# An attention and mixture-of-experts kernel: when GpSimd makes a head's products, and where VectorE's small operations stand

## The chip, the cores and the metric

One NeuronCore of a Trainium2 chip runs the whole kernel as one launch. The metric is the device time of that launch in microseconds (us). The kernel is written engine by engine: TensorE (PE), VectorE (DVE), ScalarE (ACT), GpSimd (POOL) and SyncE (SP) each have an instruction list of their own, which they work through in order, and semaphores are the only thing that orders one list against another.

## The reference

The input `x` is 8 x 256 x 512, the context `ctx` has the same shape, and 256 rows are 32 heads of 8. Cut to what matters:

```python
# attention, for each batch b and head h; k = v = ctx, q = layernorm(x)
kv  = k[i] * v[j]                               # 8 x 8 products over l = 0..511
y   = causal_conv(kv, ssm_kernel[h])            # by FFT in the reference
out = sum over i of (y + kv * D[h])[i, j] * q[i]
x   = x + out
# then the expert layer on xn = layernorm(x)
probs = softmax(xn @ router_w.T)                # 32 experts
rw, sel = top_k(probs, 4); rw = rw / sum(rw)
x   = x + sum over the 4 experts of rw * (silu(xn @ gate) * (xn @ up)) @ down
```

## The kernel before, in words

There are two stages. The first, up to about 291 us of the span, does the attention, the second layernorm, the router and the writing of each token's row to the four places that its experts read. The second does the experts' matmuls. The change touches the first stage alone.

**The first stage** runs over 16 tiles of 128 rows (`NT`), and a tile is two heads of all eight batches (`HPT` = 2). Six iterations are unrolled, eight are in a hardware loop whose body holds four, two are unrolled behind it (`over_tiles`, L273). In iteration i the engines do the following.

- SyncE loads ahead: the context of a head (`ctx_sb`) and the band of its filter (`toep`) for tile i+2, once the convolutions of that head in tile i are done (L395). It also writes padding rows and stores finished rows of x.
- GpSimd makes the products `kv` of both heads of tile i+1 (`make_kv`, L451): for each head four multiplications over 128 x 256 (L462) and one over 128 x 128 (L466), which read the context in SBUF twice and write `kv` in SBUF. Then it scatters tile i-3 (`scatter`, L469): it copies the token numbers (L474), waits for that tile's rows, and issues four indirect DMAs (L480).
- TensorE convolves: `conv(i, hp, lo)` is lo + 1 matmuls with the head's band into PSUM bank `lo` of `Y` (L547), each of which shows as two instructions of the profile. Banks 0 and 1 are one pair, 2 and 3 the other, and a pair may be overwritten once VectorE has read it (`s_prod`, L545). Between the convolutions stand four transposes and router steps of other tiles, among them `turn_q(i+1)` (L536) and `rank(i-3)` (L580, L581).
- ScalarE does both layernorms (`deviation1` of tile i+2, `make_xn1` of tile i+1, `deviation2` and `make_xn2` of tile i-1), copies the transposes out of PSUM, and takes the router's exponentials (`exp_top` of tile i-2).
- VectorE multiplies the convolutions by q. For each head and each pair of banks it has three multiplications, `straight`, `wrapped` and `opposite` (L961, L968, L974); one input is `Y` in PSUM, the other is `qT` in SBUF, and the result goes to `terms` in SBUF. Then it sums a head's terms (`sum_head`, L978) in four additions, L983, L986, L989 and L994, of 1024, 512, 256 and 256 elements a partition; both inputs are in SBUF and each addition waits for the one before. The last of them counts `s_attn`.
- Between these, VectorE does small steps of other tiles: `reciprocal` (L942), `add_x` (L999, x plus the attention), `find_max` and `find_index` (L1008, L1013), `index_to_float` (L1020, a cast of 4 elements in SBUF), `one_hot` (L1025, a comparison of two SBUF operands into 128 elements), `mark_chosen` (L1033), and for tile i-3 `pick_rows` (L1038 to L1041), `sum_rows` (L1046, L1048) and `keep_rows` (L1052, a cast that lets GpSimd scatter). The order is written out by hand in `body` (L1078 to L1116).

GpSimd's only conditions for a head's products are these two (L453, L456): the context has landed, and the convolutions that read the same `kv` buffer two tiles ago are done.

## Time and profile before

| What | Value |
|---|---|
| median of 3 runs | 656.92 us (654.33 to 666.63) |
| the profiled execution | 650.46 us |
| its span, first to last instruction | 648.8 us |
| busy in the span: PE, DVE, ACT, POOL | 551.2, 486.6, 389.6, 315.4 us |
| the 16 iterations begin on VectorE | at 14.09 us, the last at 249.09 us |
| TensorE begins the experts' stage | at 293.38 us |

The profile is one execution; the rows further down are of it. An iteration is counted here from VectorE's first `straight` of a tile to the first `straight` of the next. Row times are us from the start of the span; in a row of the timeline the first number is the start, the second the duration of the instruction or of the merged run (x4: four of them), and in brackets stands the idle time of that engine ahead of it with what ended it.

### The profile page before, as it was taken

Reading aid. Unit: us, or ns where it says so; the run is one execution under the profiler, and the core shown is the slowest. Engines: PE = TensorE matmul, PEld = TensorE weight load, DVE = VectorE, ACT = ScalarE, POOL = GpSimd, SP = SyncE. Lnnn points to the kernel's source line nnn. Section 1 sums busy time; section 2 is a strip of 40 time slices with the busy share of each in tenths; the row PEclk is TensorE's granted clock in tenths of the full one; section 3 lists DMA queues with packets and bytes.
Section 4 is the critical chain, followed back from the end, with each engine's and each line's share of the span. In section 5 each row is a group of like instructions: output and inputs, shape, how many; then the busy total and the mean of one; then the engine's idle time right before and its main releaser. Section 6 shows DMA issues by size and latency. Waiting matters only on the chain.

```text
span 648.8 us, 15082 instructions
## 1 busy us (share of the span) xinstructions
PE 551.2 (85%) x2882; PEld 464.3 (72%) x2883; DVE 486.6 (75%) x1293; ACT 389.6 (60%) x852; POOL 315.4 (49%) x343
## 2 busy tenths in 40 slices
PE   4898788888888888527999999999999999999980
PEld 2567566666666766416988888888888888888860
DVE  3888989999999899466767887777777777667730
ACT  4356556765656645713767776676767666766640
POOL 6745667776767673430233543342424352434332
PEclk9999899989998999558999999999999999999995
DMA  5557675565556543226789999989989799979665
GB/s 192 171 159 269 239 226 195 193 205 174 205 175 206 190 178 131 115 108 210 223 221 264 271 268 262 226 244 219 260 217 294 186 256 231 266 206 268 112 129 65
DMA packets 55365, 133.50 MB, mean 206 GB/s; under 512 B 6369, under 2 KB 10593, under 8 KB 51233
## 3 DMA queue, kind: packets, MB, share of 16 engines
q1 hardware_dynamic: 26448, 71.84, 32.9%
q0 software_dynamic: 16640, 38.28, 27.1%
q10 hardware_dynamic: 12240, 22.98, 11.6%
q8 instruction: 12, 0.20, 0.1%
q14 instruction: 25, 0.20, 0.1%
HBM read 79.75 MB, written 53.33 MB: 205 GB/s over the span
## 4 chain that ended last, share of the span: by engine, by line
PE 22%; issue 9%; DVE 6%; DMA 6%; ACTq 5%; ACT 4%; DVEq 2%; POOLq 1%; POOL 1%
PE Y L659 11%; PE bank L686 7%; DMA out<-kv,row_now 6%; DVE w_gu L1058 3%; ACT w_gu L796 3%; PE Y L649 2%; ACTq L873 2%; PE bank L679 1%; DVEq L1229 1%; ACT kv L870 1%; POOL out L510 1%; POOLq L503 1%; ACTq L802 1%; DVE hidT L1211 1%; ACTq L890 0%
## 5 line engine op out<-in xcount | busy, mean ns | idle before, releaser
L510 POOL DMA_INDIRECT out<-kv,row_now x80 | 129.9, 1624 | 224.8 <-DMA out<-kv,row_now 128.0
L659 PE MATMUL Y<-w_gu,xtT 128*128 x960 | 188.1, 345 | 2.2 <-DVE w_gu L1058 1.2
L547 PE MATMUL Y<-kv,toep 128*128 128x288 f32 x640 | 174.7, 426 | 3.3 <-DVE terms L974 1.8
L659 PEld LDWEIGHTS Y<-w_gu,xtT 128*128 128x128 f32 x960 | 164.1, 189 | 4.9 <-issue 4.1
L547 PEld LDWEIGHTS Y<-kv,toep 128*128 128x128 f32 x640 | 122.1, 198 | 37.9 <-issue 3.7
L686 PE MATMUL bank<-w_dn,hidT 128*128 x400 | 126.4, 418 | 10.1 <-issue 4.7
L462 POOL TENSOR_TENSOR kv<-ctx_sb 128x256 f32<-128x256 f32 x128 | 97.6, 793 | 28.0 <-DMA ctx_sb<-ctx_t 27.8
L480 POOL DMA_INDIRECT slot_rows<-xn,row_u x64 | 65.8, 1028 | 70.4 <-DVE row_u L1052 52.7
L686 PEld LDWEIGHTS bank<-w_dn,hidT 128*128 128x128 f32 x400 | 66.6, 188 | 22.4 <-issue 17.0
L1058 DVE TENSOR_TENSOR w_gu<-raw,w_gu (+1 forms) x64 | 58.6, 956 | 27.0 <-ACT w_gu L796 26.3
L1207 DVE TENSOR_TENSOR xtT<-Y,xtT 128x512 fp32r<-128x512 f32 x81 | 55.8, 689 | 27.9 <-ACT xtT L856 27.9
L862 ACT ACTIVATE hidT<-bank 128x256 fp32r<-128x256 f32 x80 | 30.1, 377 | 63.1 <-DVE picked L1218 50.9
L796 ACT ACTIVATE w_gu<-raw (+1 forms) x64 | 50.6, 838 | 20.0 <-issue 17.0
L856 ACT ACTIVATE xtT<-Y 128x512 fp32r<-128x512 f32 x81 | 47.8, 591 | 16.4 <-PE Y L649 16.4
L870 ACT ACTIVATE kv<-bank,tile_weight 128x512 f32<-128x512 f32 x80 | 54.6, 682 | 0.2 <-issue 0.2
L649 PE MATMUL Y<-ident,kv 128*128 128x128 f32 x324 | 49.5, 276 | 5.4 <-DMA kv<-slot_rows 5.4
L649 PEld LDWEIGHTS Y<-ident,kv 128*128 128x128 f32 x324 | 40.7, 142 | 16.5 <-issue 5.4
L961 DVE TENSOR_TENSOR terms<-Y,qT 128x512 f32<-128x512 f32 x64 | 43.5, 679 | 8.6 <-PE Y L547 8.0
L738 ACT ACTIVATE mv<-mv 128x1 f32<-128x1 f32 x32 | 9.4, 294 | 65.0 <-DVE mv L942 65.0
L536 PE MATMUL bank<-ident,xn 128*128 128x128 f32 x64 | 12.4, 324 | 40.3 <-ACT xn L741 40.3
L1211 DVE TENSOR_TENSOR hidT<-bank,hidT 128x256 fp32r<-128x256 f32 x80 | 33.6, 421 | 15.0 <-ACT hidT L862 14.9
L983 DVE TENSOR_TENSOR terms<-terms 128x1024 f32<-128x1024 f32 x32 | 41.6, 1301 | 0.1
(136 smaller groups left out, 751.4 us busy)
## 6 DMA issues: line engine op xcount, KB each, us to landing
raw<-weights SPq DMA_DIRECT2D x32, 1024.0 KB, 5.8
kv<-slot_rows ACTq DMA_DIRECT2D x85, 264.0 KB, 6.0
toep<-taps_d SPq DMA_DIRECT2D x32, 256.0 KB, 3.7
slot_rows<-pad_rows SPq DMA_DIRECT2D x8, 792.0 KB, 5.3
ctx_sb<-ctx_t SPq DMA_DIRECT2D x32, 192.0 KB, 2.7
out<-xr SPq DMA_DIRECT2D x16, 256.0 KB, 5.2
raw<-down_rest SPq DMA_DIRECT2D x32, 128.0 KB, 6.4
slot_rows<-pad_rows SPq DMA_DIRECT2D x6, 528.0 KB, 5.0
```

What stands on the lines that cost most here:

```text
L462: g.tensor_tensor(kv[n][:, c, 0:HALF * HC].rearrange("p (d b i) -> p d b i", d=HALF, b=B), base, shifted, ALU.mult)
L480: g.indirect_dma_start(out=slot_rows[:, :], out_offset=bass.IndirectOffsetOnAxis(ap=row_u[m][:, k:k + 1], axis=0), in_=xn2[:, m, :], in_of ...
L510: g.indirect_dma_start(out=out[:, :], out_offset=bass.IndirectOffsetOnAxis(ap=row_now[u][:, 0:1], axis=0), in_=yt[u][:, :], in_offset=None ...
L547: mm = nc.tensor.matmul(Y[:, lo, 0:NPAIR], toep[par * HPT + hp][:, (lo - m) * P:(lo - m + 1) * P], kv[par * HPT + hp][:, m, :], start=(m = ...
L649: mm = nc.tensor.transpose(bank[u % 2][:, c * P:(c + 1) * P], xt[u][:, c * P:(c + 1) * P], ident[:, :])
L659: return nc.tensor.matmul(o, xtT[u % 2][x_part][:, c * P:(c + 1) * P], w_gu[w_part][:, bass.ds(slot, 1), c * GU:(c + 1) * GU].rearrange("p ...
L686: return nc.tensor.matmul(bank[6 + u % 2][:, :], hidT[u % 2][h_part][:, c * P:(c + 1) * P], w_dn[w_part][:, bass.ds(slot, 1), c * L:(c + 1 ...
L796: nc.scalar.activation(one(w_gu[HI], slot)[:, half], one(raw, e % RING)[:, half], ACT.Copy).then_inc(s_gu_hi, 1)
L856: nc.scalar.activation(xtT[u % 2][HI][:, :], bank[u % 2][:, :], ACT.Copy).then_inc(s_xt_hi, 1)
L870: nc.scalar.activation(yt[u][:, :], bank[6 + u % 2][:, :], ACT.Copy, scale=tile_weight[:, bass.ds(t, 1)]).then_inc(s_yt, 1)
L1058: ins = v.tensor_tensor(one(w_gu[LO], slot)[:, half], one(raw, e % RING)[:, half], one(w_gu[HI], slot)[:, half].bitcast(F32), ALU.subtract)
L1207: v.tensor_tensor(xtT[u % 2][LO][:, :], bank[u % 2][:, :], xtT[u % 2][HI][:, :].bitcast(F32), ALU.subtract).then_inc(s_xt_lo, 1)
```

## The change

It has five parts, all in the first stage.

1. GpSimd waits for `s_attn` ahead of a head's products: the products of head 0 of tile i+1 follow the last addition of head 1 of tile i-1, those of head 1 follow the last addition of head 0 of tile i. (For tile 1 only head 1 waits.) Of the four scatters of tile i-3, two stand between the two heads' products and two behind them. The scatters also wait for the weights (`s_weights`), since these are made at another place now.
2. The four additions of a head are now single functions, and a small operation of another tile stands in each gap between two of them: `add_x`, `find_max` and `find_index` for head 0; the reciprocal of the exponentials' sum, the weights and the reciprocal of the first layernorm, for tile i+2 instead of i+1, for head 1. The later router steps move up accordingly: `index_to_float`, `one_hot` and `mark_chosen` stand between the products of head 1. The addition to `chosen_before` moves behind `keep_rows`.
3. `one_hot` reads the expert numbers from PSUM (`p_iota`, copied there once ahead of the loop) in place of SBUF.
4. TensorE's `rank(i-3)` stands behind all four convolutions of head 0, where it stood behind two.
5. ScalarE's `exp_top(i-2)` stands ahead of `make_xn2(i-1)`, where it stood behind it. Ahead of the loop VectorE now takes the reciprocals for tiles 0 and 1, the second of them ahead of clearing `terms[1]`.

```diff
             def make_kv(i, hp, par):
                 n = par * HPT + hp
+                if is_at_least(i, 2) or (i, hp) == (1, 1):
+                    pool.wait_ge(s_attn, (i - 1) * HPT + hp)
                 pool.wait_ge(s_ctx[n], (i - par) * (16 // 2) + 16)
...
                 if has_next(i):
                     make_kv(i + 1, 0, 1 - par)
+                if is_at_least(i, 3):
+                    fill_row(i - 3, (m - 3) % XN_RING)
+                    scatter((m - 3) % XN_RING, range(TOPK // 2))
+                if has_next(i):
                     make_kv(i + 1, 1, 1 - par)
                 if is_at_least(i, 3):
-                    scatter(i - 3, (m - 3) % XN_RING)
+                    scatter((m - 3) % XN_RING, range(TOPK // 2, TOPK))
...
-                conv(i, 0, 0, par)
-                conv(i, 0, 1, par)
+                for lo in range(NL):
+                    conv(i, 0, lo, par)
                 if is_at_least(i, 3):
                     rank(i - 3)
-                conv(i, 0, 2, par)
-                conv(i, 0, 3, par)
...
+                if is_at_least(i, 2):
+                    exp_top(i - 2)
+                if is_at_least(i, 1):
                     make_xn2(i - 1, (m - 1) % XN_RING)
-                if is_at_least(i, 2) and has_next(i):
-                    exp_top(i - 2)
...
-                v.tensor_tensor(hot[:, :, :], expert_iota[:, :].unsqueeze(1).broadcast_to([P, TOPK, E]),
+                v.tensor_tensor(hot[:, :, :], p_iota.unsqueeze(1).broadcast_to([P, TOPK, E]),
...
             reciprocal(0, mv1, s_std1, s_ln1)
+            dve.wait_ge(s_xn1, 1)
+            reciprocal(1, mv1, s_std1, s_ln1)
             v.memset(terms[1][:, :, :], 0.0).then_inc(s_terms0, 1)
             dve.wait_ge(s_terms0, HPT)
             dve.wait_ge(s_setup, SETUP)
+            v.tensor_copy(p_iota, expert_iota[:, :]).then_inc(s_iota, 1)
+            dve.wait_ge(s_iota, 1)
...
                 straight(i, par, 0, 0)
-                if has_next(i):
-                    reciprocal(i + 1, mv1, s_std1, s_ln1)
                 wrapped(par, 0, 0)
                 opposite(par, 0, 0)
                 if before3:
                     pick_rows(i - 3)
                 straight(i, par, 0, 1)
                 if before3:
-                    sum_rows(i - 3, (m - 3) % XN_RING)
+                    sum_rows(i - 3)
                 wrapped(par, 0, 1)
                 opposite(par, 0, 1)
                 if before3:
                     keep_rows(i - 3, (m - 3) % XN_RING)
-                sum_head(i, 0)
+                    add_chosen(i - 3)
+                quarter(i, 0)
                 if before:
                     add_x(i - 1)
+                half(i, 0)
                 if before2:
                     find_max(i - 2)
+                whole(i, 0)
+                if before2:
+                    find_index(i - 2)
+                finish(i, 0)
                 straight(i, par, 1, 0)
                 if before2:
-                    find_index(i - 2)
+                    index_to_float(i - 2, (m - 2) % XN_RING)
                 wrapped(par, 1, 0)
                 if before2:
-                    index_to_float(i - 2, (m - 2) % XN_RING)
+                    one_hot(i - 2, (m - 2) % XN_RING)
                 opposite(par, 1, 0)
                 if before2:
-                    one_hot(i - 2, (m - 2) % XN_RING)
+                    mark_chosen(i - 2)
                 straight(i, par, 1, 1)
-                if before2:
-                    mark_chosen(i - 2)
                 wrapped(par, 1, 1)
                 opposite(par, 1, 1)
                 if before:
                     reciprocal(i - 1, mv2, s_std2, s_ln2)
-                sum_head(i, 1)
+                quarter(i, 1)
+                if before2:
+                    invert_sum(i - 2)
+                half(i, 1)
+                if before2:
+                    scale_weights(i - 2, (m - 2) % XN_RING)
+                whole(i, 1)
+                if not isinstance(i, int) or i < NT - 2:
+                    reciprocal(i + 2, mv1, s_std1, s_ln1)
+                finish(i, 1)
```

`quarter`, `half`, `whole` and `finish` are the four additions of `sum_head`; `fill_row` is the copy of the token numbers and the waits of the old `scatter`; `invert_sum` and `scale_weights` are L1038 and L1048, `add_chosen` is L1041. Behind the loop the last three tiles' steps follow the same names, and the matmul that counts the tokens (L617) waits for `add_chosen` in place of `keep_rows`.

## Rows read from the trace of the kernel before

**Rows 1.** Busy time by stretch: length, then PE, PEld, DVE, ACT, POOL busy; clock; DMA; GB/s.

```profile
14.09:43.95 29.86, 26.89 (x106) 19.73 (x105) 24.27 (x44) 12.16 (x30) 19.43 (x28) 0.94 0.47 144
43.95:235.25 191.30, 161.71 (x773) 127.23 (x771) 176.11 (x416) 120.77 (x263) 134.17 (x176) 0.96 0.63 212
235.25:249.09 13.84, 11.65 (x59) 9.47 (x60) 12.87 (x36) 8.22 (x16) 6.04 (x9) 1.00 0.26 102
```

**Rows 2.** VectorE's waits, 43.95 to 249.09 us: total, times, longest.

```profile
DVE attnT L994 <- PE bank L556: 2.9, 4, 1.3
DVE terms L961 <- PE Y L547: 2.0, 3, 1.0
```

**Rows 3.** Timeline of VectorE, one iteration (tile 7).

```profile
123.70 0.68 DVE L961 TENSOR_TENSOR terms<-Y,qT 128x512 f32<-128x512 f32 x1
124.31 0.15 DVE L942 RECIPROCAL mv<-mv 128x1 f32<-128x1 f32 x1
...
127.03 1.23 DVE L983 TENSOR_TENSOR terms<-terms 128x1024 f32<-128x1024 f32 x1
128.40 0.69 DVE L986 TENSOR_TENSOR terms<-terms 128x512 f32<-128x512 f32 x1
...
129.80 0.42 DVE L994 TENSOR_TENSOR attnT<-terms 128x256 f32<-128x256 f32 x1
130.14 0.68 DVE L999 TENSOR_TENSOR xr<-bank,xr 128x512 f32 x1
130.74 0.19 DVE L1008 MAX8 top<-bank 128x8 f32<-128x32 f32 x1
...
134.45 1.52 DVE L983 TENSOR_TENSOR terms<-terms 128x1024 f32<-128x1024 f32 x1
...
138.87 0.68 DVE L961 TENSOR_TENSOR terms<-Y,qT 128x512 f32<-128x512 f32 x1
```

**Rows 4.** Timeline of GpSimd in the same iteration.

```profile
133.09 3.36 POOL L462 TENSOR_TENSOR kv<-ctx_sb 128x256 f32<-128x256 f32 x4
```

**Rows 5.** Timeline of VectorE, start of tile 14 and of tile 15.

```profile
235.25 0.68 DVE L961 TENSOR_TENSOR terms<-Y,qT 128x512 f32<-128x512 f32 x1
...
249.09 0.69 DVE L961 TENSOR_TENSOR terms<-Y,qT 128x512 f32<-128x512 f32 x1
```

**Rows 6.** Timeline of GpSimd and VectorE at 85 and at 148 us.

```profile
85.04 2.36 POOL L462 TENSOR_TENSOR kv<-ctx_sb 128x256 f32<-128x256 f32 x4
85.23 2.20 DVE L1020 CAST xn<-top_i 128x4 f32<-128x4 uint32 x1
...
148.39 2.37 DVE L1025 TENSOR_TENSOR hot<-expert_iota,xn 128x128 f32<-128x128 f32 x1
```

**Rows 7.** Load of a context, and GpSimd waiting for it: timeline, and the tile's landing time.

```profile
182.95 0.33 SPq L327 DMA_DIRECT2D ctx_sb<-ctx_t  x1
...
185.51 2.54 POOL L462 TENSOR_TENSOR kv<-ctx_sb 128x256 f32<-128x256 f32 x2 [1.46 <-DMA ctx_sb<-ctx_t]
...
DMA to landing us min/median/max: 2.4/2.4/2.4
```

**Rows 8.** Timeline of TensorE, 119 to 135 us.

```profile
119.50 3.66 PE L547 MATMUL Y<-kv,toep 128*128 128x288 f32 x14
...
125.90 0.65 PE L536 MATMUL bank<-ident,xn 128*128 128x128 f32 x4 [2.30 <-ACT xn L741]
...
134.03 0.30 PE L580 MATMUL bank<-chosen,upper 128*128 128x32 f32 x2
...
134.47 3.66 PE L547 MATMUL Y<-kv,toep 128*128 128x288 f32 x14
```

**Rows 9.** Timeline of VectorE, start of the kernel.

```profile
7.14 1.98 DVE L1074 MEMSET terms<- 128x2304 f32 x1 [0.43 <-issue]
14.09 0.69 DVE L961 TENSOR_TENSOR terms<-Y,qT 128x512 f32<-128x512 f32 x1 [4.97 <-PE Y L547]
16.52 0.17 DVE L942 RECIPROCAL mv<-mv 128x1 f32<-128x1 f32 x1 [1.73 <-ACT mv L735]
```

More of the change, by code:

```diff
@@ L195, in build @@
         p_count = p_small[:, 2 * E:3 * E]
+        p_iota = p_small[:, 3 * E:4 * E]
         p_tab = p_attn[0:1, 0:4 * P]
@@ L477, in scatter @@
                 pool.wait_ge(s_rows, i + 1)
+                pool.wait_ge(s_weights, i + 1)
                 hold(pool, s_pool_held)
-                for k in range(TOPK):
+            def scatter(m, copies):
+                for k in copies:
                     g.indirect_dma_start(out=slot_rows[:, :],
@@ L494, in _ @@
             for i in range(NT - 3, NT):
-                scatter(i, i % XN_RING)
+                fill_row(i, i % XN_RING)
+                scatter(i % XN_RING, range(TOPK))
             def add_rows(t, u):
@@ L785, in exp_top @@
                 if is_at_least(i, 1):
-                    act.wait_ge(s_rows, i)
+                    act.wait_ge(s_weights, i)
                 hold(act, s_act_held)
@@ L833, in _ @@
             over_tiles(act, body)
-            exp_top(NT - 3)
             keep_xn2T(NT - 2)
@@ L976, in opposite, with slots, quarter, half @@
                                 q_part(par, hp, pair, HALF, [[HALF, 2], [QB, 2 * B], [1, HALF]]), ALU.mult).then_inc(s_prod, 1)
-            def sum_head(i, hp):
-                def slots(first, count):
-                    return terms[hp][:, :, first * HD:(first + count) * HD]
+            def slots(hp, first, count):
+                return terms[hp][:, :, first * HD:(first + count) * HD]
+            def quarter(i, hp):
                 dve.wait_ge(s_prod, (i * HPT + hp + 1) * NPB)
-                v.tensor_tensor(slots(4, 4), slots(0, 4), slots(4, 4), ALU.add).then_inc(s_quarter, 1)
+                v.tensor_tensor(slots(hp, 4, 4), slots(hp, 0, 4), slots(hp, 4, 4), ALU.add).then_inc(s_quarter, 1)
+            def half(i, hp):
                 dve.wait_ge(s_quarter, i * HPT + hp + 1)
                 hold(dve, s_dve_held)
-                v.tensor_tensor(slots(4, 2), slots(4, 2), slots(6, 2), ALU.add).then_inc(s_half, 1)
+                v.tensor_tensor(slots(hp, 4, 2), slots(hp, 4, 2), slots(hp, 6, 2), ALU.add).then_inc(s_half, 1)
+            def whole(i, hp):
                 dve.wait_ge(s_half, i * HPT + hp + 1)
                 hold(dve, s_dve_held)
-                v.tensor_tensor(slots(4, 1), slots(4, 1), slots(5, 1), ALU.add).then_inc(s_whole, 1)
+                v.tensor_tensor(slots(hp, 4, 1), slots(hp, 4, 1), slots(hp, 5, 1), ALU.add).then_inc(s_whole, 1)
+            def finish(i, hp):
                 if is_at_least(i, 1):
@@ L993, in sum_head @@
                 hold(dve, s_dve_held)
-                v.tensor_tensor(attnT[:, :, hp, :], slots(4, 1), slots(8, 1), ALU.add).then_inc(s_attn, 1)
+                v.tensor_tensor(attnT[:, :, hp, :], slots(hp, 4, 1), slots(hp, 8, 1), ALU.add).then_inc(s_attn, 1)
             def add_x(i):
@@ L1033, in mark_chosen, with invert_sum, scale_weights, pick_rows @@
                 v.tensor_reduce(chosen[:, :], hot[:, :, :].rearrange("p k e -> p e k"), AX.X, ALU.add).then_inc(s_hot, 1)
-            def pick_rows(i):
+            def invert_sum(i):
                 dve.wait_ge(s_exp, i + 1)
                 v.reciprocal(top_r[:, :], top_sum[:, :]).then_inc(s_top_r, 1)
+            def scale_weights(i, m):
+                dve.wait_ge(s_top_r, i + 1)
+                if is_at_least(i, XN_RING):
+                    dve.wait_ge(s_scatter[m], scattered(i, m))
+                hold(dve, s_dve_held)
+                v.tensor_tensor(xn2[:, m, WEIGHT:WEIGHT + TOPK], top_e[:, :], top_r[:, 0:1].broadcast_to([P, TOPK]), ALU.mult).then_inc(s_weights, 1)
+            def pick_rows(i):
                 dve.wait_ge(s_rank, i + 1)
                 v.tensor_tensor(hot_row[:, :, :], hot[:, :, :], p_rank.unsqueeze(1).broadcast_to([P, TOPK, E]), ALU.mult).then_inc(s_hot_row, 1)
-                v.tensor_tensor(chosen_before[:, :], chosen_before[:, :], chosen[:, :], ALU.add)
-            def sum_rows(i, m):
+            def add_chosen(i):
+                v.tensor_tensor(chosen_before[:, :], chosen_before[:, :], chosen[:, :], ALU.add).then_inc(s_chosen_before, 1)
+            def sum_rows(i):
                 dve.wait_ge(s_hot_row, i + 1)
@@ L1119, in _ @@
             pick_rows(NT - 3)
-            sum_rows(NT - 3, (NT - 3) % XN_RING)
+            sum_rows(NT - 3)
+            add_chosen(NT - 3)
             keep_rows(NT - 3, (NT - 3) % XN_RING)
@@ L1129, in _ @@
                     reciprocal(NT - 1, mv2, s_std2, s_ln2)
+                invert_sum(i)
                 pick_rows(i)
-                sum_rows(i, m)
+                scale_weights(i, m)
+                sum_rows(i)
+                add_chosen(i)
                 keep_rows(i, m)
```

11 lines of the change are left out of this document (6 added, 5 removed).

## The prediction

> **What bounds the kernel now.** I read the slices of the page first, then the busy time by stretch, then VectorE's waits, then the timeline of single iterations. The change touches the attention stage, so its price is read there. Between tile 2 and tile 14 (191.3 us) VectorE is busy 176.1 us, 92%; TensorE 161.7, POOL 134.2, ScalarE 120.8 [rows 1]. VectorE waits for another engine only 4.9 us in those 13 iterations [rows 2]; the rest of its idle time is the short gaps between dependent operations. So an iteration lasts as long as VectorE's list. TensorE has room: from 119.50 to 134.47 us it runs one iteration's list in 14.97 us, of which 2.30 us is one wait for xn, so its own work is at most 12.7 us [rows 8].
>
> VectorE's list is not one length. Tiles 2 to 14 take 205.14 us in 13 iterations (43.95 to 249.09), 15.78 us each [rows 1, 5]. The one behind which GpSimd has no products left to make, tile 14, takes 13.84 us [rows 5]; a usual one takes 15.17 [rows 3]. In that usual one the same four additions take 3.11 us for head 0 (127.03 to 130.14) and 4.42 for head 1 (134.45 to 138.87), where GpSimd's products begin at 133.09 [rows 3, 4]. These products take 3.36 us for four, where four beside no addition took 2.36 [rows 4, 6]. So additions with two inputs in SBUF and GpSimd's products hold each other up. The multiplications that read PSUM don't show this: `straight` at 123.70, which ran beside products, took 0.68 us like the others [rows 3]. Longer iterations hold a worse case: a cast of four elements took 2.20 us, and the comparison into `hot` 2.37; the cast began 0.19 us after GpSimd had begun a head's products and ended with them [rows 6].
>
> **The change, part by part.**
>
> *The products.* GpSimd's head takes 2.36 us for four [rows 6], and the fifth, half as large, I estimate at 0.3 to 0.5: 2.8 us. Head 0's would begin at the start of the iteration and end near 3.1 us, head 1's would begin behind the last addition of head 0. VectorE's multiplications of a head last 127.03 - 123.70 = 3.3 us [rows 3]. So both fit beside the multiplications, if started at once, and the additions are alone. That takes the iteration from 15.78 to the 13.84 us of tile 14: 1.94 us. I take all of it, then add back what still collides.
>
> *The gaps.* Between two dependent additions VectorE idles 0.14 us (127.03 + 1.23 to 128.40), and independent ones overlap by about 0.07 (130.14 + 0.68 against 130.74) [rows 3]. `add_x` in a gap takes it over whole, 0.21 us. The five others last 0.15 to 0.27 us, and in a gap cost nothing or little: about 0.07 each saved for a reciprocal of 0.15 (124.31), more for the maximum of 0.19 [rows 3]; estimate 0.5 us for the five. Together 0.7, so 13.1 us. Below, 0.4 if semaphores take as long as the small operations; above, six gaps of 0.21 = 1.3.
>
> *What still collides.* Two casts and one small addition keep SBUF operands and stand beside products. `keep_rows` and `add_chosen` come at 2.9 us, as head 0's products end: 0.15 us. `index_to_float` stands behind the first `straight` of head 1. The last addition of head 0 lasts 0.42 us, the next operation begins 0.34 us after it (129.80 to 130.14) and `straight` holds 0.61 (123.70 to 124.31) [rows 3], so the cast comes 0.53 us behind the end of that addition, whose semaphore starts GpSimd. How soon? A context load issued at 182.95 landed 2.4 us later, 185.35, and GpSimd began at 185.51: 0.16 us, with one more wait behind [rows 7]. With two more I take 0.2 to 0.3. So the cast arrives 0.23 to 0.33 us into the first product. Rows 3 and 4 have an operation that came 0.19 us into a product (third of 0.585 us each, 134.26; addition at 134.45) and lost 1.52 - 1.23 = 0.29 us: it got in at the end of that one product. Rows 6 have one that came 0.19 us into the first product and lost 2.04, waiting out all four. Bounds for the cast are thus 0 (it comes first) and 2.05 us; I take 0.2, by the addition's row, because it comes later into the product than either. The iteration is then 13.1 + 0.15 + 0.2 = 13.45 us.
>
> The Trainium skill (SBUF — State Buffer, "Who interferes with whom") says that a cast between SBUF operands can take the port pair shared with GpSimd, and that the loser blocks for the other's whole instruction. By that the cast would lose at most the rest of one product, under 0.4 us, and the iteration would stay below 13.65; the row of 2.20 us differs, since that cast waited through four instructions.
>
> *`one_hot` from PSUM.* The cases of 2.37 us [rows 6] can't return if it behaves like the multiplications, of which one input also lies in PSUM; one copy ahead of the loop, some 0.2 us.
>
> *The reciprocals of the first layernorm.* TensorE's 2.30 us wait for xn [rows 8] shrinks, as the reciprocal comes an iteration's end earlier. That is cover, not gain: VectorE sets the time. It is needed, since TensorE's 12.7 us must fit into 13.45.
>
> *`rank` behind four convolutions.* From the last multiplication of a tile to the next tile's `hot_row` VectorE takes about 3.1 us (the sum) + 1.3 = 4.4. In that time TensorE must do the 14 matmuls, 3.66 us, and `rank`, 0.44 (134.03 to 134.47) [rows 8]: 4.1 us and some latency. Just covered; at worst 0.5 us an iteration if the cover fails, and this is what is late next.
>
> *`exp_top` ahead of `make_xn2`.* ScalarE is busy 120.8 of 191.3 us [rows 1], about 10 us of an iteration of 13.45, and VectorE wants the exponentials only in the middle of head 1's additions. I take nothing; if ScalarE comes late, VectorE waits there, and I allow up to 0.5 us an iteration.
>
> *The start.* The reciprocal for tile 1 waited for ScalarE until 16.52 us [rows 9]; it now stands ahead of clearing `terms[1]` (1.98 us and 0.43 idle) and the copy. So tile 0 begins at about 16.69 + 2.4 + 0.4 = 19.5 us instead of 14.09: 5.4 us later. But tiles 0 and 1 took 29.86 us [rows 1], with the wait of 1.73 inside [rows 9] and products beside additions. Without these, and with few router steps, I estimate 12.2 each: tile 2 begins near 43.9, as before. Bounds -1 to +2 us.
>
> *Sum.* Tiles 2 to 14: 13 x (15.78 - 13.45) = 30.3 us. Tile 15 gains its gaps and the count a little, 0.8. Start 0. Together 31 us off the profiled execution of 650.46: 619.4. The median shown, 656.92, is 6.5 us above that execution. If that excess is the luck of long iterations, it goes too; if it lies elsewhere, it stays and gives 625.9. I take 623.
>
> **The rivals.**
>
> *The cast waits out the products* each time. For: the long cast of rows 6 came 0.19 us into a first product, close to my 0.23. Against: the addition of rows 3. GpSimd repeats its start from VectorE's semaphore, so it would recur in all 13 iterations: 13.25 + 2.05 = 15.3 us, saving 13 x 0.48 + 0.8 = 7 us: 643.5 to 650, which is about no change. That a cast can contend at all is the rule of the Trainium skill named above.
>
> *GpSimd becomes late.* If the two scatters ahead of head 1's products end a microsecond late (the copy of token numbers held up by head 0's first addition would do), the products reach into head 1's additions. A head that collides throughout costs 4.42 - 3.11 = 1.31 us [rows 3], a late end perhaps 0.8: 14.25 us, saving 13 x 1.53 + 0.8 = 20.7 us: 630 to 636. Against: the list of GpSimd is far shorter than the iteration, 134.2 of 191.3 us with the collisions in it [rows 1].
>
> *Slower.* If GpSimd's two late scatters run into the next iteration, head 0's products start about 2 us late and `keep_rows` falls into their first part: it loses 2.05 us as well as the other cast, 13.1 + 4.1 = 17.2 us; 13 x 1.4 = 18.5 us more: 669 to 675. It decides where head 0's products begin over 1.9 us behind the last addition. Against: by my count the late scatters end about 2 us before the iteration does.
>
> *The orders cancel*, TensorE's loop of rank and convolution holding the time near 15.5: within 1%.
>
> **How the numbers follow.** Forecast 0.60 (range of its own 612 to 632), GpSimd late 0.11, the cast waiting 0.22, cancelled 0.03, slower 0.04. What this kernel's measurement can tell from no change is 2%, 13 us. Faster by over 2% (under 643.8): 0.60 + 0.11 = 0.71, and a little of the third, whose execution may land there: 0.72; within 2%: 0.24; slower: 0.04. The range starts at 610 (13.0 us an iteration, no excess) and ends at 648, inside the waiting case, which leaves out about 2 in 10.
>
> **What would show it.** Right: iterations near 13.4 us, all of nearly one length; additions of 1.23, 0.69, 0.42 and 0.42 us in both heads; products of head 1 in 2.4 us for four, begun 0.2 to 0.3 us behind `finish`; the cast under 0.5 us; VectorE still the engine that waits least. Wrong: the cast at 2 us; TensorE waiting for `Y` or VectorE for `rank` in most iterations; tile 2 beginning well after 44 us.

## The result and the profile after

The changed kernel takes 621.5 us (median; 615.57 to 631.65), the kernel before 659.6 us on the same chip (654.33 to 666.63): a ratio of 0.936, 95% interval 0.922 to 0.950. It is faster, by a little over 6%. The ratio is of the fast runs of each kernel alone (of the changed one 615.57 and 615.75 us); the medians are of all runs. The forecast was 623 us with a range of 610 to 648.

The profiled execution of the kernel after took 615.57 us, span 613.8. Against the span of 648.8 before:

| piece | before, us | after, us | difference |
|---|---|---|---|
| start to tile 2 | 43.95 | 41.97 | -1.98 |
| tiles 2 to 14 (13) | 205.14 | 170.29 | -34.85 |
| tile 15 and the end of the attention stage | 44.29 | 43.32 | -0.97 |
| experts' stage to the end | 355.4 | 358.2 | +2.8 |

So the time went where the change is: 2.68 us from each of the 13 iterations, 15.78 to 13.10. The experts' stage is the same code in every kernel here, yet it lasted 355 to 391 us in their profiled executions; so the experiments below are compared by the iterations of tiles 2 to 14, not by their totals.

The busy time by stretch in the kernel after (columns: length, then PE, PEld, DVE, ACT, POOL busy with instructions; granted TensorE clock; DMA share; GB/s) answers to [rows 1]:

```profile
18.08:41.97 23.89, 21.28 (x92) 15.85 (x90) 22.31 (x44) 9.48 (x24) 8.32 (x15) 1.00 0.56 168
41.97:212.26 170.29, 165.14 (x830) 129.51 (x829) 166.65 (x451) 127.89 (x280) 123.99 (x191) 1.00 0.72 246
```

In the loop VectorE is now busy 166.65 of 170.29 us, 98%, where it was 92%. TensorE's work per tile is 165.14 / 13 = 12.70 us: it has come within half a microsecond of being the bound itself. The waits over the same stretch (us in total, times, longest) say it from the other side; TensorE waits for VectorE, and VectorE for nothing of weight:

```profile
DVE terms L973 <- issue: 0.3, 1, 0.3
...
PE Y L559 <- DVE terms L986: 5.1, 13, 0.6
```

One iteration on VectorE, the timeline of the kernel after (start, duration, line, operation), answers to [rows 3]:

```profile
123.29 1.21 DVE L995 TENSOR_TENSOR terms<-terms 128x1024 f32<-128x1024 f32 x1
124.42 0.68 DVE L1017 TENSOR_TENSOR xr<-bank,xr 128x512 f32 x1
125.03 0.67 DVE L1000 TENSOR_TENSOR terms<-terms 128x512 f32<-128x512 f32 x1
125.62 0.18 DVE L1026 MAX8 top<-bank 128x8 f32<-128x32 f32 x1
125.85 0.42 DVE L1005 TENSOR_TENSOR terms<-terms 128x256 f32<-128x256 f32 x1
...
126.41 0.43 DVE L1012 TENSOR_TENSOR attnT<-terms 128x256 f32<-128x256 f32 x1
126.75 0.68 DVE L973 TENSOR_TENSOR terms<-Y,qT 128x512 f32<-128x512 f32 x1
127.35 0.30 DVE L1038 CAST xn<-top_i 128x4 f32<-128x4 uint32 x1
...
128.03 0.28 DVE L1043 TENSOR_TENSOR hot<-bank,xn 128x128 f32<-128x128 f32 x1
...
130.15 1.23 DVE L995 TENSOR_TENSOR terms<-terms 128x1024 f32<-128x1024 f32 x1
131.29 0.15 DVE L1056 RECIPROCAL top_r<-top_sum 128x1 f32<-128x1 f32 x1
```

The additions take 1.21 to 1.23, 0.67 to 0.69, 0.42 to 0.46 and 0.42 to 0.43 us in both heads and in all iterations from tile 3 on; the 1.52, 1.30 and 0.62 us of the kernel before are gone. `add_x` fills the gap behind the first addition, the maximum that behind the second. GpSimd over the same time, which answers to [rows 4]:

```profile
125.69 0.98 POOL L487 DMA_INDIRECT slot_rows<-xn,row_u  x1 [0.31 <-issue]
127.00 2.35 POOL L466 TENSOR_TENSOR kv<-ctx_sb 128x256 f32<-128x256 f32 x4 [0.33 <-DVE attnT L1012]
129.32 0.45 POOL L470 TENSOR_TENSOR kv<-ctx_sb 128x128 f32<-128x128 f32 x1
```

Its products of head 1 begin at 127.00, 0.16 us behind the end of the last addition (126.41 + 0.43), and take 2.35 us for four where those of [rows 4] took 3.36. The "[0.33 <-DVE attnT ...]" at the end of the line is a pause: the scatter was done at 126.67, and GpSimd stood for 0.33 us until VectorE let it start. In the other iterations that scatter, this pause is 0.11 to 0.34 us; it comes back in the experiments. The cast at 127.35 asks 0.35 us into the first product and takes 0.30 us instead of 0.16. It does so in 8 of the 13 iterations; in the others it takes 0.21 or 0.22.

### The profile page after: what moved, and what is told of

The parts are those of the page before. It is cut to its first block, busy times and chain, and to the rows that moved or that the text cites. A ratio compares the mean times of both kernels' runs of the same rounds, so it can differ in the third digit from the quotient of the medians.

```text
span 613.8 us, 15144 instructions
## 1 busy us (share of the span) xinstructions
PE 543.0 (88%) x2882; PEld 456.6 (74%) x2883; DVE 462.4 (75%) x1294; ACT 388.9 (63%) x852; POOL 290.5 (47%) x343
## 3 DMA queue, kind: packets, MB, share of 16 engines
q10 hardware_dynamic: 12240, 22.98, 12.2%
## 4 chain that ended last, share of the span: by engine, by line
PE 30%; issue 8%; DVE 6%; ACTq 5%; ACT 5%; DVEq 3%; DMA 2%; POOLq 0%; POOL 0%
PE Y L671 15%; PE bank L698 10%; PE Y L661 3%; DVE w_gu L1085 3%; ACT w_gu L808 3%; ACTq L885 2%; PE bank L691 2%; DVEq L1275 1%; DMA out<-kv,row_now 1%; ACT kv L882 1%; ACTq L902 1%; ACTq L814 1%; DVE hidT L1257 1%; DVEq L1085 0%; DMA kv<-slot_rows 0%
## 5 line engine op out<-in xcount | busy, mean ns | idle before, releaser
L559 PE MATMUL Y<-kv,toep 128*128 128x288 f32 x640 | 170.0, 417 | 9.0 <-DVE terms L986 7.4
L559 PEld LDWEIGHTS Y<-kv,toep 128*128 128x128 f32 x640 | 118.3, 192 | 48.9 <-DVE terms L986 11.1
L466 POOL TENSOR_TENSOR kv<-ctx_sb 128x256 f32<-128x256 f32 x128 | 75.5, 618 | 46.0 <-DVE attnT L1012 42.5
L1279 DVE TENSOR_TENSOR hid<-gate,Y 128x192 f32<-128x192 f32 x80 | 28.1, 351 | 15.8 <-ACT gate L907 9.3
L995 DVE TENSOR_TENSOR terms<-terms 128x1024 f32<-128x1024 f32 x32 | 39.7, 1239 | 0.1
L907 ACT ACTIVATE gate<-Y 128x192 f32<-128x192 f32 x80 | 26.6, 333 | 15.3 <-PE Y L671 15.2
```

The source lines that it names most:

```text
L466: g.tensor_tensor(kv[n][:, c, 0:HALF * HC].rearrange("p (d b i) -> p d b i", d=HALF, b=B), base, shifted, ALU.mult)
L559: mm = nc.tensor.matmul(Y[:, lo, 0:NPAIR], toep[par * HPT + hp][:, (lo - m) * P:(lo - m + 1) * P], kv[par * HPT + hp][:, m, :], start=(m = ...
```

## The experiments

Means are of tiles 2 to 14: (start of tile 15 - start of tile 2) / 13. The kernel before has 15.78 us, the kernel after 13.10; the iterations of the kernel after last from 12.68 to 13.53 us, but two profiles of nearly the same order, the kernel after and e6, agree tile by tile within 0.05. Each kernel ran once with a profile, unless said otherwise.

**e1: the new order without the wait.** The kernel after, with GpSimd's wait for the additions taken away:

```diff
-                if is_at_least(i, 2) or (i, hp) == (1, 1):
-                    pool.wait_ge(s_attn, (i - 1) * HPT + hp)
```

> The changed kernel without GpSimd's wait for the head's last addition; all else of the change stays, also the split scatters. Theory (the collisions were most of the loss, and the wait ends them): the additions collide again, so the mean iteration of tiles 2 to 14, now 13.10 us, goes up by 1 to 2 us, to 14.1 to 15.1, and the iterations differ again by over 1 us; additions of 0.88 and 1.3 us return. The long cases of the comparison into hot stay away, since it reads PSUM now. Rival (the filled gaps and the moved reciprocals, rank and exponentials are the gain, and GpSimd hides anyway): at most 13.4 us, all of one length.

Measured: 15.77 us, above the 14.1 to 15.1 expected. The whole gain is gone. How it goes was not what was expected either. Most additions keep their 1.23 and 0.69 us, and a small operation pays, here between two additions of head 1. GpSimd and VectorE in the timeline of e1:

```profile
134.94 1.56 POOL L485 DMA_INDIRECT slot_rows<-xn,row_u  x1 [0.30 <-issue]
136.52 2.35 POOL L464 TENSOR_TENSOR kv<-ctx_sb 128x256 f32<-128x256 f32 x4
...
136.41 2.90 DVE L1061 TENSOR_TENSOR xn<-top_e,top_r 128x4 f32<-128x4 f32 x1
```

The scaling of four weights takes 2.90 us, to the end of the fifth product. This is so in 7 of the 13 iterations (2.90 to 2.92), and in one an addition of 256 elements takes 3.00; in the others additions and small operations collide one by one (an addition 0.88 for 0.69, the scaling 0.58 for 0.15), and four times VectorE waits for TensorE, up to 1.3 us.

**e2: the wait without the new order.** The kernel before, with the wait and the two scatters ahead of head 1's products and two behind, nothing else:

```diff
+                if is_at_least(i, 2) or (i, hp) == (1, 1):
+                    pool.wait_ge(s_attn, (i - 1) * HPT + hp)
...
                     make_kv(i + 1, 0, 1 - par)
+                if is_at_least(i, 3):
+                    fill_row(i - 3, (m - 3) % XN_RING)
+                    scatter((m - 3) % XN_RING, range(TOPK // 2))
+                if has_next(i):
                     make_kv(i + 1, 1, 1 - par)
```

> The kernel before with GpSimd's wait and the split scatters alone; no operation of VectorE, TensorE or ScalarE is moved. Theory: the collisions end, an iteration of tiles 2 to 14 falls from 15.78 us to 13.84 (the one of tile 14) plus 0.1 to 0.5 for the cast, and the comparison from SBUF, which now stand beside head 1's products: 13.9 to 14.4. That would make the wait 70 to 80 per cent of the gain in the loop and the gaps 0.7 us. Rival: 15 us or more, as the order of VectorE was the gain.

Measured: 15.12 us, where 13.9 to 14.4 were expected. The additions are alone, as expected (1.23 and 0.69), but the cast now takes 1.27 or 1.28 us in 10 of the 13 iterations: it asks 1.52 us into the products and ends with the fifth. So the wait by itself is worth 0.66 us, the order by itself nothing (e1), both 2.68. They are not two terms of a sum.

**e3: the kernel after with the additions adjacent** and the small operations where they were before.

```diff
                 quarter(i, 0)
+                half(i, 0)
+                whole(i, 0)
+                finish(i, 0)
                 if before:
                     add_x(i - 1)
-                half(i, 0)
...
                 wrapped(par, 1, 0)
                 if before2:
-                    one_hot(i - 2, (m - 2) % XN_RING)
+                    index_to_float(i - 2, (m - 2) % XN_RING)
```

> The changed kernel with the four additions of a head again next to each other, the small operations behind them (maximum, index, cast, comparison at the places they had before), nothing else undone. Theory: every gap of 0.14 us and the lost overlap return: 13.10 plus 0.5 to 0.9, 13.6 to 14.0 us an iteration, as VectorE sets the time. Rival (TensorE sets the time by now, since it waits for Y only about 0.4 us an iteration): under 13.4 us.

Measured: 15.10 us, where I had expected 14.0 at most: as in e2 the cast takes 1.28 us. This one kernel shows two kinds of collision side by side. Timeline of GpSimd and VectorE in e3:

```profile
122.33 1.07 POOL L487 DMA_INDIRECT slot_rows<-xn,row_u  x1 [0.30 <-issue]
123.43 2.36 POOL L466 TENSOR_TENSOR kv<-ctx_sb 128x256 f32<-128x256 f32 x4
131.61 2.36 POOL L466 TENSOR_TENSOR kv<-ctx_sb 128x256 f32<-128x256 f32 x4 [2.97 <-DVE attnT L1012]
...
124.95 1.29 DVE L1038 CAST xn<-top_i 128x4 f32<-128x4 uint32 x1
131.69 0.56 DVE L1063 TENSOR_TENSOR xn<-top_e,top_r 128x4 f32<-128x4 f32 x1
```

Head 1's products begin at 123.43, 0.03 us behind the scatter (122.33 + 1.07): VectorE's last addition had ended at 123.10, while GpSimd was still busy, so there is no pause. The cast that meets them asks 1.52 us in and waits to the end of the fifth product, 1.12 us more than alone. Head 0's products begin at 131.61 behind a pause of 2.97 us. The scaling that meets them asks 0.08 us in, takes 0.56 and is through at 132.25, at about the end of the first product (a quarter of 2.36 us: 132.20).

**e5: GpSimd a little later.** The kernel after with three more semaphore steps on GpSimd ahead of head 1's products, which moves the burst against the cast:

```diff
+                if hp and is_at_least(i, 2):
+                    for _ in range(3):
+                        hold(pool, s_pool_held)
```

> The changed kernel, with three semaphore increments of GpSimd between the wait and head 1's products, so that these begin a little later and the cast, which now comes 0.35 us into the first product and takes 0.30 us, comes earlier into it. Theory (a request that comes under 0.2 us into a product of a fresh burst waits for all four): if the cast comes 0.05 to 0.2 us in, it takes 1.9 to 2.3 us and the iteration goes to about 15 us. Rival (the loser waits for one instruction): the cast takes 0.4 to 0.6 us, the iteration stays below 13.5. If it comes before the products begin, 0.16 us under either.

Measured: 13.38 us. The cast asks 0.09 us into the first product and gets in behind that one:

```profile
130.56 2.36 POOL L469 TENSOR_TENSOR kv<-ctx_sb 128x256 f32<-128x256 f32 x4 [0.57 <-DVE attnT L1015]
...
130.65 0.55 DVE L1041 CAST xn<-top_i 128x4 f32<-128x4 uint32 x1
```

So an early arrival, the condition of my rival "the cast waits out the products", doesn't make it wait out all four. It costs 0.25 us more than in the kernel after, and the iteration is 0.28 longer.

**e13: the cast one place later.**

```diff
                 straight(i, par, 1, 0)
+                wrapped(par, 1, 0)
                 if before2:
                     index_to_float(i - 2, (m - 2) % XN_RING)
-                wrapped(par, 1, 0)
+                opposite(par, 1, 0)
```

> The kernel after with the cast one place later, behind the second multiplication of head 1, and the comparison and the marking one place later each. The cast then asks about 0.9 us into GpSimd's products, which were started by a semaphore. In e2 and e3 the cast asked 1.5 us into products that followed an indirect DMA of GpSimd's without a pause, and took 1.28 us, to the end of the fifth. (a) What decides is whether the products were queued behind a GpSimd instruction: in a burst started by a semaphore the cast waits at most for the product that is running: 0.2 to 0.6 us, tiles 2 to 14 at 13.0 to 13.4 us each. (b) What decides is how far into the burst the cast asks: it waits for the end of the fifth product: 1.7 to 2.1 us, tiles 14.6 to 15.0. (c) The one-instruction rule of the Trainium skill (SBUF page) holds everywhere, which is (a) here; it can't tell why e2 and e3 took 1.28. I hold (a).

Measured: 13.19 us. The cast asks 0.80 us into the burst and takes 0.42, to 1.22, about the end of the second product (2 x 0.59 = 1.18):

```profile
129.73 2.36 POOL L466 TENSOR_TENSOR kv<-ctx_sb 128x256 f32<-128x256 f32 x4 [0.33 <-DVE attnT L1012]
...
130.53 0.42 DVE L1038 CAST xn<-top_i 128x4 f32<-128x4 uint32 x1
```

How far into the burst it asks is not what decides. The trace of e2 shows it later in the burst too: in tile 2 the products of head 1 begin behind a pause of 3.15 us, and the cast, which asks 1.76 us in, is through with the fourth product; in a later tile they begin 0.03 us behind an indirect DMA, and the cast, which asks 1.53 us in, waits for the end of the fifth. Timeline of GpSimd and VectorE in e2:

```profile
48.08 2.36 POOL L464 TENSOR_TENSOR kv<-ctx_sb 128x256 f32<-128x256 f32 x4 [3.15 <-DVE attnT L1003]
49.84 0.62 DVE L1029 CAST xn<-top_i 128x4 f32<-128x4 uint32 x1
...
93.24 2.36 POOL L464 TENSOR_TENSOR kv<-ctx_sb 128x256 f32<-128x256 f32 x4
94.77 1.27 DVE L1029 CAST xn<-top_i 128x4 f32<-128x4 uint32 x1
```

Over the profiles of all these kernels, VectorE operations beside GpSimd's products lost more than 0.9 us 35 times: 34 times in a burst that began within 0.04 us of the end of an indirect DMA, once in one that followed the other head's products as closely. With bursts that began behind a pause, of 0.11 us or more, there were some 165 collisions that cost more than 0.12 us, and none lost as much as 0.5, whether VectorE's addition had ended the pause or, as in the kernel before, the landing of a context. Not every burst without a pause is bad: of 58 that began directly behind an indirect DMA and in which an operation lost over 0.12 us, 24 held no loss over 0.9; that of [rows 4] is one of them. Why, the traces don't tell. So a collision in a burst behind a pause was short each time, and one without might be long. That the pause itself makes the difference, as products queued directly behind a GpSimd instruction hand over less often, is my reading, not shown: no run changes the pause alone.

**e4: the comparison from SBUF again.**

```diff
-                v.tensor_tensor(hot[:, :, :], p_iota.unsqueeze(1).broadcast_to([P, TOPK, E]),
+                v.tensor_tensor(hot[:, :, :], expert_iota[:, :].unsqueeze(1).broadcast_to([P, TOPK, E]),
```

> The kernel after with the comparison into hot reading its list of experts from SBUF again instead of PSUM. In the kernel after the comparison asks about 1.03 us into GpSimd's products of head 1 and takes 0.28 us; tiles 2 to 14 take 13.10 us each. Three theories. (a) The operation with two SBUF inputs waits out every product that GpSimd has queued: it takes 1.5 to 2.0 us, and tiles 2 to 14 take 14.4 to 14.8 us each. (b) It waits only for the end of the product that is running, as the Trainium skill's SBUF page would have it: it takes 0.3 to 0.9 us, tiles 13.1 to 13.7. (c) The place in PSUM is of no use, because such a comparison doesn't meet GpSimd: 0.28 to 0.32 us and 13.1. My prediction held that the cases of 2.37 us can come back without it, which is (a); I hold (a).

Measured: 13.14 us; theory (a), which was mine, is wrong here. The comparison asks 1.02 us into the burst, and with its SBUF input takes 0.32 us against 0.28:

```profile
128.49 0.32 DVE L1043 TENSOR_TENSOR hot<-expert_iota,xn 128x128 f32<-128x128 f32 x1
```

The list of experts in PSUM is worth 0.04 us an iteration. The cases of 2.37 us [rows 6] stay away without it. Their bursts began 0.02 and 0.03 us behind an indirect DMA, and neither the kernel after nor e4 has such a burst in the 13 iterations.

**e6: rank between the convolutions again.**

```diff
-                for lo in range(NL):
-                    conv(i, 0, lo, par)
+                conv(i, 0, 0, par)
+                conv(i, 0, 1, par)
                 if is_at_least(i, 3):
                     rank(i - 3)
+                conv(i, 0, 2, par)
+                conv(i, 0, 3, par)
```

> The kernel after with rank between the second and third convolution again, as in the kernel before. Tiles 2 to 14 take 13.10 us each in the kernel after. (a) The place of rank is worth nothing once VectorE is the bound: TensorE has rank done earlier than VectorE wants it, the last two convolutions come 0.44 us later and still ahead of VectorE's need: 13.0 to 13.2. (b) TensorE's convolutions are late by it and VectorE waits for Y: up to 0.44 us more, 13.4 to 13.6. (c) Rank behind four convolutions was itself late, so undoing it gains: under 13.0. I hold (a).

Measured: 13.09 us. The place of `rank` is worth nothing in either direction.

**e10: the exponentials behind `make_xn2` again.**

```diff
-                if is_at_least(i, 2):
-                    exp_top(i - 2)
                 if is_at_least(i, 1):
                     make_xn2(i - 1, (m - 1) % XN_RING)
+                if is_at_least(i, 2):
+                    exp_top(i - 2)
```

> The kernel after with ScalarE's exponentials behind the second layernorm's normalisation again, as in the kernel before. In the kernel after they are done 1.5 us before VectorE wants their sum (116.68 and 118.19 in one iteration); behind make_xn2 with its wait, two operations and the table load they would be done near 120.5. (a) VectorE, which asks for the sum between two of its additions, waits about 2.3 us in each iteration: tiles 2 to 14 take 15.0 to 15.6 us each instead of 13.10. (b) As my prediction's step had it, the move is worth nothing or at most 0.5 us: 13.1 to 13.6. I hold (a): the move of the exponentials is what makes the new place of the reciprocal of the sum free.

Measured: 15.58 us, 2.48 more than the kernel after. One wait explains most of it; VectorE's waits from tile 2 to tile 15, and one of them in the timeline of e10:

```profile
DVE top_r L1056 <- ACT top_e L800: 28.3, 13, 2.4
```

```profile
116.00 1.23 DVE L995 TENSOR_TENSOR terms<-terms 128x1024 f32<-128x1024 f32 x1
119.42 0.16 DVE L1056 RECIPROCAL top_r<-top_sum 128x1 f32<-128x1 f32 x1 [2.20 <-ACT top_e L800]
119.54 0.69 DVE L1000 TENSOR_TENSOR terms<-terms 128x512 f32<-128x512 f32 x1
```

28.3 us in 13 iterations are 2.2 us each, between the first and the second addition of head 1. In e10 the exponentials stand behind `make_xn2`, which itself waits for VectorE's reciprocal just ahead of these additions. In the kernel after, the exponentials are done at 116.68 and VectorE asks at 118.19:

```profile
116.49 0.19 ACT L800 ACTIVATION_READ_ACCUMULATOR top_e<-top,neg_top 128x1 f32 x1
...
118.19 0.16 DVE L1056 RECIPROCAL top_r<-top_sum 128x1 f32<-128x1 f32 x1
```

**e11: e3 with the cast back in its place**, and `add_x`, the maximum and the index ahead of head 0's additions.

```diff
+                if before:
+                    add_x(i - 1)
+                if before2:
+                    find_max(i - 2)
+                    find_index(i - 2)
                 quarter(i, 0)
                 half(i, 0)
                 whole(i, 0)
                 finish(i, 0)
                 straight(i, par, 1, 0)
+                if before2:
+                    index_to_float(i - 2, (m - 2) % XN_RING)
```

> The additions of both heads stand adjacent again, as in e3, where tiles 2 to 14 took 15.10 us with a cast of 1.28 us that asked 1.5 us into the products. Here the cast is put back to where the kernel after has it, behind the first multiplication of head 1; add_x, the maximum and the index stand ahead of head 0's additions. (a) The gaps between dependent additions and the waits between the small operations are worth about 1.0 us and the place of the cast the other 1.0: cast 0.30 us, tiles 14.0 to 14.2. (b) The gaps are worth what the prediction took, 0.7: 13.7 to 13.9. (c) The place of the cast is nearly the whole loss: under 13.5. I hold (a).

Measured: 15.81 us, which none of the theories had. The cast is back at 0.30 us, but the edit opened a new wait. VectorE asks for `add_x`'s input 1.2 us earlier than in the kernel after, and TensorE isn't there yet:

```profile
DVE xr L1017 <- PE bank L568: 10.4, 13, 1.5
```

While VectorE stands there, TensorE comes to wait for it too: its waits for VectorE's multiplications are 27.7 us between tiles 2 and 15, 5.1 in the kernel after. VectorE's waits for TensorE make up 1.1 us of the 2.71 that an iteration is longer (0.8 of it the one shown); the rest isn't told apart. So e11 doesn't price the gaps. It says that `add_x` in the gap also buys TensorE time.

**e12: head 1's gaps alone.** Its three small operations ahead of its additions instead of between them:

```diff
+                if before2:
+                    invert_sum(i - 2)
+                if not isinstance(i, int) or i < NT - 2:
+                    reciprocal(i + 2, mv1, s_std1, s_ln1)
+                if before2:
+                    scale_weights(i - 2, (m - 2) % XN_RING)
                 quarter(i, 1)
-                if before2:
-                    invert_sum(i - 2)
                 half(i, 1)
-                if before2:
-                    scale_weights(i - 2, (m - 2) % XN_RING)
                 whole(i, 1)
-                if not isinstance(i, int) or i < NT - 2:
-                    reciprocal(i + 2, mv1, s_std1, s_ln1)
                 finish(i, 1)
```

> The kernel after with the three small operations of head 1 (the reciprocal of the sum of exponentials, the reciprocal for the next layernorm, the scaling of the weights) ahead of the first addition of head 1 instead of between its additions. This prices the gaps of one head by themselves. In the kernel after, head 1 takes 3.19 us from the start of its first addition to the end of its last, with the three inside; in e11, without them, it took 3.19 us too. (a) The three are free in the gaps, and outside they cost what they take there: 0.4 to 0.6 us, tiles 2 to 14 at 13.5 to 13.7 us each. (b) The gaps are worth nothing because something else is the bound: 13.1 to 13.2. (c) The exponentials come late for the earlier place (116.68 against about 117.0): VectorE waits for ScalarE and tiles take 13.8 and more, with a wait of the reciprocal for ScalarE in the rows. I hold (a).

Measured: 13.49 us, 0.39 more, just under what (a) gave. The timeline of e12 shows the four additions with nothing between them:

```profile
131.89 0.14 DVE L1056 RECIPROCAL top_r<-top_sum 128x1 f32<-128x1 f32 x1
...
132.33 1.22 DVE L995 TENSOR_TENSOR terms<-terms 128x1024 f32<-128x1024 f32 x1
133.70 0.69 DVE L1000 TENSOR_TENSOR terms<-terms 128x512 f32<-128x512 f32 x1
134.54 0.43 DVE L1005 TENSOR_TENSOR terms<-terms 128x256 f32<-128x256 f32 x1
135.10 0.43 DVE L1012 TENSOR_TENSOR attnT<-terms 128x256 f32<-128x256 f32 x1
```

From 132.33 to 135.53 they take 3.20 us; in the kernel after, with three operations inside, they take 3.19 (117.05 to 120.24). In the gaps the three are free.

**e8: the cast first**, ahead of head 1's first multiplication, which is to say ahead of GpSimd's start.

```diff
-                straight(i, par, 1, 0)
                 if before2:
                     index_to_float(i - 2, (m - 2) % XN_RING)
+                straight(i, par, 1, 0)
```

> The kernel after with the cast of the index ahead of head 1's first multiplication instead of behind it. In the kernel after, GpSimd starts 0.16 us behind the end of head 0's last addition, and the cast asks 0.35 us into the first product and takes 0.30 us against 0.16 alone. Here it asks about 0.25 us before GpSimd starts. (a) The cast is done first: 0.16 us, tiles 2 to 14 take 12.9 to 13.0 us each (13.10 in the kernel after). (b) The cast makes GpSimd late instead, or now waits out the first product: 0.5 us and more, tiles 13.2 to 13.5. I hold (a).

Measured: 12.99 us, 0.11 less; the cast takes 0.16 to 0.17 us.

```profile
127.61 0.17 DVE L1038 CAST xn<-top_i 128x4 f32<-128x4 uint32 x1
...
127.86 2.36 POOL L466 TENSOR_TENSOR kv<-ctx_sb 128x256 f32<-128x256 f32 x4 [0.33 <-DVE attnT L1012]
```

**e9: e8, and `terms[1]` cleared before the wait for ScalarE.** Timed in five rounds.

```diff
-            dve.wait_ge(s_xn1, 1)
-            reciprocal(1, mv1, s_std1, s_ln1)
             v.memset(terms[1][:, :, :], 0.0).then_inc(s_terms0, 1)
...
+            dve.wait_ge(s_xn1, 1)
+            reciprocal(1, mv1, s_std1, s_ln1)
```

> The cast ahead of head 1's first multiplication, as in e8, and ahead of the loop terms[1] cleared before VectorE waits for ScalarE's value for tile 1 instead of behind that wait. In the kernel after VectorE idled 8.53 us up to that value at 15.25 us, then cleared for 1.98 us and began tile 0 at 18.08 us. Here tile 0 should begin near 16.0 us and tile 2 near 39.9 (41.97 in the kernel after), tiles 2 to 14 take 12.9 to 13.0 us each: some 4 us less than the kernel after, 617 us, a ratio of 0.93 to the kernel before. The rival: tile 0 begins 2 us earlier but TensorE or ScalarE are not ready, and tile 2 stays near 42.

Measured: 13.00 us an iteration, and tile 0 begins at 15.43 us instead of 18.08. But tile 2 begins at 41.37, not 39.9, since tile 0 now waits for TensorE, as the rival had it; VectorE in the timeline of e9:

```profile
15.43 0.69 DVE L973 TENSOR_TENSOR terms<-Y,qT 128x512 f32<-128x512 f32 x1
...
18.73 0.69 DVE L973 TENSOR_TENSOR terms<-Y,qT 128x512 f32<-128x512 f32 x1 [1.96 <-PE Y L559]
```

TensorE's first 20 convolution instructions run from 10.70 to 18.69 us (10.84 to 18.33 in the kernel after). The median is 620.4 us (609.12 to 637.57), a ratio of 0.940, interval 0.925 to 0.954, to the kernel before: no difference from the kernel after that this measurement can tell. It is the shorter of the two by its pieces (attention stage 253.66 us against 255.58 in one profile each), and isn't shown to be faster as a whole.

## Why the prediction came out near

**What bounds the kernel** held: VectorE's list sets the iteration, TensorE's work is 12.7 us a tile. The forecast of 13.45 us an iteration was 0.35 too long, and several terms share in that.

**The products** (-1.94 us). The additions are alone, as forecast. But the step took this as one effect of the wait, and the runs say it is an effect of wait and order together: the wait alone moves the additions out of the way and the cast into it (e2, 0.66 us), the order alone moves a small operation into it (e1, nothing). What joins them, by my reading, is the pause of 0.33 us in the kernel after. The operations in the gaps make head 0's sum end after GpSimd's second scatter, so the products start behind a pause; with the additions adjacent the sum ends before, and they don't (e3).

**The gaps** (-0.7 us) were mis-sized. Head 1's are worth 0.39 us (e12). From e3 to the kernel after there are 2.0 us, of which the cast is 0.93 in the mean of the 13 iterations, and the scaling, which in e3 meets head 0's products in 6 of them, 0.17; this leaves about 0.9 for both heads, by subtraction. That is about 0.2 of the 0.35.

**The cast** (+0.2 us) lost 0.14 in 8 of the 13 iterations and 0.05 in the others, arriving at 0.35 us where I had 0.23 to 0.33; GpSimd woke in 0.16 us, under the 0.2 to 0.3 forecast. e8 gives 0.11 back. `keep_rows` and `add_chosen`, put at 0.15, lost 0.06 in the mean. The choice between the two rows was right, its reason wrong, and so in part luck: not the arrival decides between 0.3 and 2 us (e5, e13, the rows of e2). In every burst that began behind a pause the loss was under 0.5 us, and the one that held the cast of 2.20 us in [rows 6] did not begin so; but neither did the burst of [rows 4], which gave me the 0.2. My rival had its condition in the wrong place, and by this reading would have come true in part if the second scatter had ended a few tenths later: the sum ends 0.17 us behind it (126.84 and 126.67). I didn't try that by itself. What the Trainium skill says (SBUF — State Buffer, "Who interferes with whom"), that the loser blocks for the other's whole instruction, agrees with e5 and e13 (0.55 and 0.42 us), and not with the 1.28 us of e2 and e3 nor the 2.90 of e1, which span several instructions; there the measurement decides.

**`one_hot` from PSUM** was to take the cases of 2.37 us away. This step failed: the operand's place is worth 0.04 us, and with the operand in SBUF the cases stay away too (e4). What kept them away is, by my reading, the new start of the products behind a pause.

**`exp_top`**, which I put at nothing and at most 0.5 us, cost nothing, as forecast: no wait of VectorE for it is left in the kernel after. But its weight is what I mis-sized most: without the move the iteration is 2.48 us longer (e10). I had looked at ScalarE's busy share; what counted was when VectorE asks, now between two additions that TensorE and GpSimd wait for. The forecast still came out, because the change makes the move.

**`rank`** was "just covered", and e6 shows that it is, in either place. TensorE's wait for xn is gone from its rows, as forecast.

**The start** was forecast at 19.5 us for tile 0 and 43.9 for tile 2; the profile has 18.08 and 41.97, and tiles 0 and 1 took 11.72 and 12.17 us where I had estimated 12.2 each. The experiments that have the start of the kernel after began tile 0 at 17.96 to 19.72 us and tile 2 at 41.85 to 46.04. The rows of the start, of the kernel after and of e8, show VectorE's wait for ScalarE's value of tile 1:

```profile
15.25 0.16 DVE L954 RECIPROCAL mv<-mv 128x1 f32<-128x1 f32 x1 [8.53 <-ACT mv L747]
15.84 1.98 DVE L1103 MEMSET terms<- 128x2304 f32 x1 [0.43 <-issue]
```

```profile
16.64 0.16 DVE L954 RECIPROCAL mv<-mv 128x1 f32<-128x1 f32 x1 [9.87 <-ACT mv L747]
```

It idled 8.53 us in the one and 9.87 in the other, so the 2 us are within what this start varies by. **The tail** gave 0.97 us for 0.8. The rivals with a late GpSimd did not occur: in front of head 0's products it waits 1.29 us for VectorE (the products at 120.41), so its late scatters end 1.0 us before the iteration does (119.12 and 120.16), where I had counted 2.

In the sum the loop gave 34.85 us where 30.3 were forecast, and the start 2.0 where nothing was; the experts' stage took 2.8 back. The forecast of 623 lies 1.5 us from the median, and this closeness is in part luck: for the profiled execution the sum gave 619.4 us and 615.57 were measured, while the median lies 5.9 us above that execution, where I had allowed 3.6.

## What to carry to other kernels

Between dependent VectorE operations a gap of 0.14 us is room for an independent small operation, at no cost if its inputs are there; check when they are there, since the same place between two additions cost 2.2 us with the exponentials late. Where two engines collide in SBUF, try a semaphore behind which the second engine is already standing: in these runs no collision in a burst that began behind such a pause, 0.11 us or more, cost over one instruction's length. That the pause is the cause stays open. And one part of an interlocked change can be worth nothing by itself, so measure its parts both alone and taken away.

## What was unexpected of the hardware

An operation on four elements a partition can wait about as long as one on 512 (an addition of 3.03 us in the kernel before): 2.90 us for a product of four weights, 1.28 and 2.20 us for casts that take 0.16 alone, each to the end of the fourth or fifth of GpSimd's products. All such waits were in bursts that followed another GpSimd instruction, mostly an indirect DMA, within 0.04 us. A multiplication with one input in PSUM kept its 0.68 us beside the products throughout. And GpSimd slowed too where the additions met it: 3.36 us for four products against 2.35 beside multiplications that read PSUM.
